# A perceiver-like block on one core: dense feed-forward norms pipelined by chunk, expert up-projection turned round, routing pipelined over its groups

## What was changed

It has three parts.

- Dense feed-forward and scan. The scale, the shift and the bias row after the first norm, and the scale and shift after the second, are done by GpSimd. The second norm, the add to X and the moments for the scan's norm are taken chunk by chunk, one chunk behind the matmuls, with the root on ScalarE per chunk. The diagonal matrices of the convolution have a buffer of their own and are built at the start of the feed-forward. In the scan the product u = delta * xc and the two splits of B and C move from VectorE to GpSimd.
- Expert tile loop. The up-projection takes 128x128 blocks of W1 as the stationary operand and the transposed rows as the moving one, so the hidden values come out transposed; the 4 transposes per tile and VectorE's bias add are gone. VectorE copies the tile's W1 and b1 (128x516) into one of 4 buffers, two tiles ahead, and ScalarE adds the bias in its activation, now 4 instructions of 128x128 per tile.
- Routing. Four tiles are transposed into one bank and copied out by one instruction; the normed rows and transposes of the next group are issued before the ranks of this one; the rows of each group have their own buffer, so no group waits for an earlier scatter; the loops over groups are unrolled.

The core of the diff:

```diff
+            def root(act, c):
+                act.wait_ge(Z["var_ready"], c + 1)
+                nc.scalar.activation(fnt[:, 1, :], fnt[:, 0, :], ACT.Sqrt).then_inc(Z["root_ready"], 1)
+            def scale_shift(pool, c):
+                x = X1[:, tiles(c), :]
+                pool.wait_ge(Z["n2_ready"], c + 1)
+                nc.gpsimd.tensor_tensor(x, x, rows("ln2_g"), ALU.mult)
+                pool.drain()
+                nc.gpsimd.tensor_tensor(x, x, rows("ln2_b"), ALU.add).then_inc(Z["y_ready"], 1)
...
                 def prepare(c, q):
-                    x = x1s[:, q, :, :]
+                    if not (isinstance(c, int) and c < 2):
+                        dve.wait_ge(Z["x1_ready"], c - 1)
+                        dve.wait_ge(Z["tr_done"], c - 1)
                     for k in range(TPC):
-                        normalised(X1, TPC * c + k, x1s[:, q, k, :])
...
-                    nc.vector.tensor_tensor(x, x, rows("ln1_b"), ALU.add).then_inc(Z["x_ready"], 1)
-                    dve.drain()
-                    nc.vector.tensor_tensor(X1[:, bass.ds(TPC * c, TPC), :], x, rows("b2"), ALU.add)
-                    dve.drain()
-                def chunk(c, q):
-                    if not is_last(c):
-                        prepare(c + 1, 1 - q)
-                    zs = X1[:, bass.ds(TPC * c, TPC), :]
+                        last = normalised(X1, TPC * c + k, x1s[:, q, k, :])
+                    last.then_inc(Z["n1_ready"], 1)
+                def at(v, c):
+                    return v[:, bass.ds(c, 1), :, :].rearrange("p a r k -> p (a r k)")
+                def add_up(c, q):
+                    zs = X1[:, tiles(c), :]
+                    dve.wait_ge(Z["x1_ready"], c + 1)
                     dve.wait_ge(Z["down_done"], c + 1)
                     nc.vector.tensor_tensor(zs, zs, PS[:, DN[q], :].rearrange("p (k d) -> p k d", d=D), ALU.add)
...
+                def correct(c):
+                    dve.wait_ge(Z["root_ready"], c + 1)
+                    correct_root(dve, lambda k: fnt[:, k, :], at(frstd, c)).then_inc(s("F_moments"), 1)
+                    dve.drain()
+                def second_norm(c):
+                    for k in range(TPC):
+                        one = lambda v: v[:, bass.ds(c, 1), 0, k:k + 1].rearrange("p a k -> p (a k)")
+                        x = tile_of(X1, TPC * c + k)
+                        last = nc.vector.tensor_scalar(x, x, one(fmean), one(frstd), ALU.subtract, ALU.mult)
+                    last.then_inc(Z["n2_ready"], 1)
+                def close(c):
+                    dve.wait_ge(Z["y_ready"], c + 1)
+                    x = X[:, tiles(c), :]
+                    nc.vector.tensor_tensor(x, x, X1[:, tiles(c), :], ALU.add)
+                    dve.drain()
+                    for k in range(TPC):
+                        nc.vector.bn_stats(fst[:, bass.ds(c + 1, 1), 1, k, :].rearrange("p a s -> p (a s)"),
+                                           tile_of(X, TPC * c + k))
+                def chunk(c, q):
+                    if not isinstance(c, int) or c + 2 < CHUNKS:
+                        prepare(c + 2, q)
+                    if not is_first(c):
+                        correct(c - 1)
+                        second_norm(c - 1)
+                    add_up(c, q)
+                    if not is_first(c):
+                        close(c - 1)
+                    moments(c)
                 prepare(0, 0)
-                chunks(dve, chunk)
-                moments_vector(dve, "F2")
-                def close(c, q):
-                    x = x1s[:, q, :, :]
-                    dve.wait_ge(Z["g_done"], c + 1)
-                    nc.vector.tensor_tensor(x, x, rows("ln2_b"), ALU.add)
-                    dve.drain()
-                    xr = X[:, bass.ds(TPC * c, TPC), :]
-                    nc.vector.tensor_tensor(xr, xr, x, ALU.add)
-                    dve.drain()
-                    for k in range(TPC):
-                        take_stats(X, TPC * c + k)
-                def open_(c, q):
-                    for k in range(TPC):
-                        last = normalised(X1, TPC * c + k, x1s[:, q, k, :])
-                    last.then_inc(Z["n_done"], 1)
-                open_(0, 0)
-                def chunk2(c, q):
-                    dve.drain()
-                    if not is_last(c):
-                        open_(c + 1, 1 - q)
-                    close(c, q)
-                chunks(dve, chunk2)
+                prepare(1, 1)
+                nc.vector.memset(fst[:], 0.0)
+                for m in range(HALVES):
+                    for k in range(DCONV):
+                        nc.vector.tensor_scalar(convd[:, m, k, :], ident[:], convw[:, m, k:k + 1], None, ALU.mult)
                 dve.drain()
+                chunks_peeled(dve, chunk)
+                correct(CHUNKS - 1)
+                second_norm(CHUNKS - 1)
+                close(CHUNKS - 1)
+                moments(CHUNKS)
+                correct(CHUNKS)
...
+                    x = x1s[:, q, :, :]
+                    pool.wait_ge(Z["n1_ready"], c + 1)
+                    nc.gpsimd.tensor_tensor(x, x, rows("ln1_g"), ALU.mult)
+                    pool.drain()
+                    nc.gpsimd.tensor_tensor(x, x, rows("ln1_b"), ALU.add).then_inc(Z["x_ready"], 1)
+                    pool.drain()
+                    nc.gpsimd.tensor_tensor(X1[:, tiles(c), :], x, rows("b2"), ALU.add).then_inc(Z["x1_ready"], 1)
                 def chunk(c, q):
-                    pool.wait_ge(Z["n_done"], c + 1)
-                    x = x1s[:, q, :, :]
...
-                    flat = lambda x: x[:, q, :, :].rearrange("p m n -> p (m n)")
-                    nc.vector.tensor_tensor(flat(u), flat(delta), flat(xc), ALU.mult)
-                    dve.drain()
...
                     for n in range(DSTATE):
                         dve.wait_ge(Z["bb_done"], DSTATE * c + n + 1)
+                        if n == 0:
+                            dve.wait_ge(Z["u_ready"], c + 1)
                         bx = PS[:, B_X:B_X + HALVES, :]
...
+                def inputs(c, q):
+                    pool.wait_ge(Z["delta_ready"], c + 1)
+                    flat = lambda x: x[:, q, :, :].rearrange("p m n -> p (m n)")
+                    nc.gpsimd.tensor_tensor(flat(u), flat(delta), flat(xc), ALU.mult).then_inc(Z["u_ready"], 1)
+                front = ((11, split1), (12, split2), (14, inputs))
+                table = {n: [(False, step)] for n, step in front}
+                table[0] = [(False, norms)]
+                table[LAG - 1] = [(True, gated)]
...
                 norms(0, 0)
+                feed["scale_shift"](pool, CHUNKS - 1)
+                for _, step in front:
+                    step(0, 0)
                 chunks(pool, chunk)
...
-            B_T, B_UP, B_TZ, B_DN, B_LG, B_RK = (0, 1), (2, 3), (4, 5), (6, 7), (2, 3), (4, 5)
+            B_T, B_UP, B_DN, B_LG, B_RK = (0, 1), (2, 3, 4, 5), (6, 7), (2, 3), (4, 5)
...
-                    for k in range(GT):
-                        t = GT * g + k
-                        pe.wait_ge(Z["xn_ready"], base["xn_ready"] + t + 1)
-                        nc.tensor.transpose(PS[:, B_T[k % 2], 0:P], XN[:, par, 0, k, 0:D], ident[:]
-                                            ).then_inc(Z["tr_done"], 1)
-                        pe.wait_ge(Z["xT_ready"], base["xT_ready"] + t + 1)
-                        nc.tensor.matmul(PS[:, B_LG[par], k * EXPERTS:(k + 1) * EXPERTS], gxT[:, k % 2, :],
-                                         W["gate"][:], start=True, stop=True).then_inc(Z["lg_done"], 1)
...
+                    for h in range(PARTS):
+                        i = PARTS * g + h
+                        pe.wait_ge(Z["xn_ready"], base["xn_ready"] + i + 1)
+                        if i >= 2:
+                            pe.wait_ge(Z["xT_ready"], base["xT_ready"] + i - 1)
+                        for k in range(TPC):
+                            last = nc.tensor.transpose(PS[:, B_T[h], k * P:(k + 1) * P], XN[:, g, 0, TPC * h + k, 0:D],
+                                                       ident[:])
+                        last.then_inc(Z["tr_done"], 1)
+                    for h in range(PARTS):
+                        i = PARTS * g + h
+                        pe.wait_ge(Z["xT_ready"], base["xT_ready"] + i + 1)
+                        for k in range(TPC):
+                            at = (TPC * h + k) * EXPERTS
+                            last = nc.tensor.matmul(PS[:, B_LG[g % 2], at:at + EXPERTS],
+                                                    gxT[:, h, k * P:(k + 1) * P], W["gate"][:], start=True, stop=True)
+                        last.then_inc(Z["lg_done"], 1)
+                def ranks(g):
                     pe.wait_ge(Z["oh_ready"], base["oh_ready"] + g + 1)
...
-                with pe.Fori(0, GROUPS // 2) as i:
-                    for par in range(2):
-                        group(2 * i + par, par)
+                logits(0)
```

(120 more changed lines are left out.)

216 lines of the change are left out of this document (116 added, 100 removed).

## The program it belongs to

```python
# layer 0
x = x + cross_attention_with_dense_ffn(norm(x), context)   # ends with the lines below
#   x1  = layernorm(query + attn_out, ln1_g, ln1_b)
#   ffn = gelu(x1 @ W1 + b1) @ W2 + b2          # 128 -> 512 -> 128
#   out = layernorm(x1 + ffn, ln2_g, ln2_b)
x = x + selective_scan(norm(x))                 # 256 channels, 16 states
x = x + experts_U(norm(x))                      # top 2 of 8, relu
# layer 1
x = x + cross_attention(norm(x), context)
x = x + self_attention(norm(x))
x = x + experts_V(norm(x))                      # top 1 of 8, gelu

# an expert layer, for each row and each expert e chosen for it
logits = xn @ Wg (+ gate_b);  weight, e = top_k(logits)
y_e = act(xn @ W1[e] + b1[e]) @ W2[e] + b2[e]   # 128 -> 512 -> 128
out = sum over chosen e of weight * y_e
```

## The kernel as it stood

| what | before |
|---|---|
| median of 3 runs (lowest to highest) | 2196.97 us (2187.75 to 2204.83) |
| the profiled execution, its span | 2190.79 us, 2188.9 us |
| TensorE matmul busy | 1712.5 us (78%) |
| VectorE busy | 1372.6 us (63%) |
| ScalarE busy | 885.2 us (40%) |
| GpSimd busy | 699.0 us (32%) |
| mean granted TensorE clock, share of full speed | 0.882 |
| chain that ended last, share of the span | PE 58%, DVE 23%, issue 6%, DVEq 4%, POOL 3% |

### Profiler output for the unedited kernel

The page is one execution under the profiler, slowest core; times in us unless marked ns, Lnnn a source line. Parts: engine busy times, 40 slices in busy tenths (PEclk is TensorE's granted clock), DMA queues, the critical chain, the costliest instruction groups (busy, mean ns, idle before and its releaser), DMA issues.

```text
span 2188.9 us, 54913 instructions
## 1 busy us (share of the span) xinstructions
PE 1712.5 (78%) x20019; PEld 1072.3 (49%) x20052; DVE 1372.6 (63%) x2454; ACT 885.2 (40%) x1862; POOL 699.0 (32%) x468
## 2 busy tenths in 40 slices
PE   2999997438877877887653899489999799975496
PEld 1777765213323332332232677356666466654374
DVE  4666665658899999999733444555555466653233
ACT  2555544236556655655321233134333333331132
POOL 0111100106665655565547233211111122313332
PEclk9999998768889988988955999799999899995698
DMA  4000030000000000000001111300001200000113
GB/s 123 16 14 17 14 130 0 0 0 0 1 0 0 0 0 0 0 0 0 0 27 60 49 49 50 101 17 14 14 14 50 90 2 0 0 2 21 44 50 100
DMA packets 81508, 58.78 MB, mean 27 GB/s; under 512 B 12797, under 2 KB 74101, under 8 KB 81168
## 3 DMA queue, kind: packets, MB, share of 16 engines
q1 hardware_dynamic: 73728, 42.89, 6.9%
q0 software_dynamic: 6656, 12.70, 1.7%
q10 hardware_dynamic: 1040, 2.10, 0.4%
HBM read 41.80 MB, written 16.89 MB: 27 GB/s over the span
## 4 chain that ended last, share of the span: by engine, by line
PE 58%; DVE 23%; issue 6%; DVEq 4%; POOL 3%; ACT 2%; DMA 2%; POOLq 1%; SPq 0%; ACTq 0%
DVE hs L1285 10%; PE PS L474 6%; PE PS L1465 5%; DVE PS L1279 5%; PE PS L1484 4%; PE PS L511 3%; PE PS L479 3%; PE PS L518 3%; PE PS L1077 3%; PE PS L501 2%; PE PS L1474 2%; POOL rows_by_expert L1716 2%; PE PS L432 2%; PE PS L528 2%; DVEq L1281 2%
## 5 line engine op out<-in xcount | busy, mean ns | idle before, releaser
L1320 POOL TENSOR_TENSOR hC<-hs,Cb 128x1024 f32<-128x1024 f32 x128 | 320.1, 2501 | 276.9 <-DVE hs L1285 262.9
L811 POOL TENSOR_TENSOR qexp<-qT,mask 128x512 f32<-128x512 f32 (+1 forms) x96 | 127.4, 1328 | 730.9 <-DVE qT L616 457.3
L1285 DVE TENSOR_TENSOR_SCAN hs<-dA,PS 128x1024 f32<-128x1024 f32 x128 | 292.7, 2286 | 20.4 <-issue 19.9
L1077 PE MATMUL PS<-hC,ident 128*128 128x512 f32 x512 | 288.3, 692 | 13.3 <-POOL hC L1320 9.9
L628 DVE TENSOR_REDUCE negm<-PS 128x8 bf16<-128x1024 f32 (+1 forms) x160 | 195.0, 1219 | 57.1 <-PE PS L432 52.4
L1174 ACT ACTIVATE dA<-delta,Aneg 128x504 f32<-128x504 f32 x256 | 167.9, 705 | 29.1 <-DVE delta L1243 28.7
L1077 PEld LDWEIGHTS PS<-hC,ident 128*128 128x128 f32 x512 | 109.4, 220 | 137.4 <-issue 108.7
L773 ACT ACTIVATE pT<-PS 128x512 f32<-128x512 f32 x192 | 107.4, 595 | 164.6 <-PE PS L479 102.9
L1279 DVE TENSOR_TENSOR PS<-u,PS 128x1024 f32<-128x1024 f32 x128 | 157.1, 1227 | 23.3 <-PE PS L1089 10.7
L1669 DVE TENSOR_TENSOR zs<-PS,b1b 128x512 f32<-128x512 f32 x112 | 77.4, 692 | 122.6 <-PE PS L1465 116.5
L474 PE MATMUL PS<-qexp,kT 32*128 32x256 f32 x1024 | 144.9, 400 | 3.7 <-ACT pT L770 1.6
(11 more groups left out here) (267 smaller groups left out, 3388.4 us busy)
## 6 DMA issues: line engine op xcount, KB each, us to landing
ctxb<-in_ctx SPq DMA_DIRECT2D x64, 128.0 KB, 2.1
E_W<-in_ffn_W SPq DMA_DIRECT2D x32, 256.0 KB, 5.2
xin<-rows_by_expert SPq DMA_DIRECT2D x112, 65.0 KB, 1.8
b1b<-in_ffn_b SPq DMA_DIRECT2D x2, 2048.0 KB, 9.7
yb<-rows_by_token_U SPq DMA_DIRECT2D x16, 256.0 KB, 4.2
yb<-rows_by_token_V SPq DMA_DIRECT2D x8, 256.0 KB, 3.8
out<-X SPq DMA_DIRECT2D x8, 256.0 KB, 3.9
rows_by_expert<-XN,idx_g POOLq DMA_INDIRECT x96, 2.3
```

Of the source, the lines that this page charges most:

```text
L811: nc.gpsimd.tensor_tensor(qexp[:, p, 0:QN].rearrange("p (b h q) -> p b h q", b=BPT, h=HG), qT[:, p, :].rearrange("p (b q) -> p b q", b=BPT ...
L1077: last = nc.tensor.matmul(PS[:, B_Y[m], :], ident[:], hC[:, n % NX, m, :], start=n == 0, stop=n == DSTATE - 1)
L1285: nc.vector.tensor_tensor_scan(hs[:, n % NH, :, :].rearrange("p m n -> p (m n)"), dA[:, n % NA, :, :, :].rearrange("p m b q -> p (m b q)") ...
L1320: nc.gpsimd.tensor_tensor(hC[:, n % NX, :, :], hs[:, n % NH, :, :], Cb[:, n % 2, :].unsqueeze(1).to_broadcast([P, HALVES, CHUNK]), ALU.mul ...
```

## On the chip

Change in run time: -5.7%.

The changed kernel takes 2069.36 us, the median of 4 runs (2067.47 to 2074.72), against 2193.37 us for the kernel before, timed beside it (2187.75 to 2204.83). The ratio is 0.9432, with a 95% interval of 0.9388 to 0.9477, so it is 124 us faster. The span of the profiled execution is 2067.1 us, against 2188.9 us.

A forecast was written before the change was run, and what follows sets the result against it. Different stages had different bounds: VectorE before and in the scan, TensorE in U's tile loop, GpSimd's scatters in U's routing, latency in V's. 44 - 7 + 12 + 39 + 3 + 14 = 105 us off gave 2092 us, range 2055 to 2125 us.

The forecast's parts named there:

- The second norm hidden behind the matmuls: Between dense feed-forward and scan: with second norm and moments taken chunk by chunk only the last chunk stays, 44 us off.
- Fuller chunks in the feed-forward: Dense feed-forward: more work on VectorE and GpSimd and a root with table loads on ScalarE, 7 us back over eight chunks.
- The scan: Scan chunks, bound by VectorE: it loses u and two splits in seven chunks, some 20 us, counted as 12 us.
- The price I took: Scan: u at 1.23 us alone and two smaller splits, in seven chunks some 20 us of VectorE's time.
- that discount: Scan: GpSimd takes the moved work late in each chunk, so some 20 us were counted as 12 us.
- The tile loops: Expert tile loops, U's bound by TensorE: no transposes and a slightly cheaper up-projection, 0.35 us a tile, 39 us over 112 tiles.
- U's routing: Routing in U: nearly bound by GpSimd's 64 scatters, 62.65 us busy plus issue gaps, so only about 3 us gained.
- V's routing: Routing in V: bound by latency between VectorE, TensorE and ScalarE; four groups gain some 3.5 us each, 14 us.
- The way to the slower side that was named: GpSimd's passes slow VectorE in feed-forward and delay scan states, expert loop turns to VectorE: about 2230 us; slower, chance 0.02.
- The other half of that way: Expert tile loop: its pace turns from TensorE to VectorE's copy and its waits, helping use up the gains; no separate size.

## Review

### Why the prediction came out right, and which of its terms did not

The time fell by 124 us, from 2193.37 to 2069.36 us, and the forecast was 105 us, to 2092 us. It fell because four stretches that bound their stages were shortened. The main cause is the expert tile loops, which cost TensorE less per tile: they are 50.6 us of the 121.8 us between the two profiled spans, and with this part of the change alone the kernel was 48 us faster. The scan's VectorE queue lost two splits and a product, 30.7 us in the trace; with the splits put back the kernel took 24 us more, with the product put back 7.5 us more. The second norm no longer stands between feed-forward and scan, which is 26 us net in the trace. V's routing, pipelined, gives 18.5 us more there. The last two are read from the traces alone: no run undoes them by themselves, but with the tile loops changed alone their stages kept their length to within 0.4 us. The parts of the forecast, one by one:

- **The second norm hidden behind the matmuls: 44 us forecast, 43.7 us measured.** TensorE's idle time ahead of the scan went from 49.1 to 5.4 us.
- **Fuller chunks in the feed-forward: 7 us given back forecast, 17 us measured.** From the first transposes to the end of the last down-projection the stage grew from 73.6 to 91.0 us. The step that failed is the size of this term. I had counted VectorE's passes at their undisturbed length and looked for the extra in ScalarE's root and table loads. Leaving the root and its loads out changed nothing in the whole (ratio 0.9433 against 0.9432) and took 2.2 us off the stage in the trace. Leaving GpSimd's two passes behind the norm out took 11 us off it. VectorE's queue sets the chunk. It waits 1.25 us in each chunk for those passes. Besides, its products of 128x8 take 1.2 us beside another pass of GpSimd and 0.17 us otherwise, and the four operations of its second norm take up to 2.1 us instead of 1.1 us together. All stretched operations together add about 13 us to its queue; no run shows what the stage is worth without them.
- **The scan: 12 us forecast, 31 us measured.** This is the largest miss. Two steps failed. The price I took was that of the scan's front, where GpSimd is idle, and there the first split took 0.69 us. In the chunks it started 0.03 us behind GpSimd's product of 2.35 us and took 2.86 us, the median of its eight instances. And of the some 20 us that I counted I took off 8 us, because GpSimd does the work late in each chunk; nothing of that discount shows. With the two splits back on VectorE the kernel took 2093.3 us, 24 us more, of which 20.5 us are in the scan, and the long split was back; at its short length it would have been 10 us. With the product back the scan took 11.7 us more. The Trainium skill, in "SBUF — State Buffer", section "SBUF: two separate sides", says why: a VectorE operation with two SBUF inputs, or in a 2-port perf mode, and a GpSimd operation that reads SBUF share one pair of ports, whoever comes first holds it for its whole instruction, and the other waits fully. The traces agree with that rule in both orders. Behind the product the split took 2.86 us, where 2.35 and 0.69 us one after the other would end 3.01 us after its start. Where the split came first, by 0.04 us, it kept its 0.69 us and the product took 2.87 us. The 128x8 products beside a pass of 1.26 us end within 0.03 us of its end.
- **The tile loops: 39 us forecast, 50.6 us measured.** The reason was right, and 0.35 us a tile was U's number only: U came from 2.55 to 2.18 us, and V, in its steady part, to 1.89 us, 0.66 us less. The terms that I named, 0.44 us for the transposes of the hidden values and 0.06 us for the up-projection, make about 0.5 us, of which I took 0.35 us without a reason. What I left out is the down-projection: in V 1.08 us passed on average from its start to the next up-projection's before, gaps included, and 0.90 us now. U kept the smaller gain because VectorE took the pace over: without the multiplication by the gate weight U's tile also ran in 1.90 us, and its loop and sum were 16.6 us shorter.
- **U's routing: 3 us gained forecast, 1 us lost measured.** GpSimd's 64 scatters are the bound and take 83 us before and 82 us after. What differs is when the first one starts, and that is 2.3 us later after the start of the scan's last projection (31.0 us instead of 28.7 us). The likely reason is that the next group's rows and transposes now stand in front of the first group's ranks; no run tests it.
- **V's routing: 14 us forecast, 18.5 us measured.** It has half the scatters and was bound by latency, and each of four groups was to gain 3.5 us. From one group's scatters to the next's went from 19.1 to 14.7 us, and the last group's scatters, with no group's rows prepared behind them, follow those of the third at once. The first ones start 1.7 us later, as in U.

The misses partly cancel. The feed-forward and U's routing came out 14 us worse than forecast, and the scan, the tile loops and V's routing 35 us better, so the total is nearer the forecast than its terms are.

The way to the slower side that was named, GpSimd's new passes slowing VectorE, is real. In the feed-forward the wait for GpSimd's two passes behind the second norm is worth 11 us. In the scan the change moved work out of exactly that conflict, which outweighed it. The other half of that way, a tile loop whose pace VectorE sets, came true for U and kept some 17 us of gain back.

### What to carry to other kernels

Price an operation by its instances inside the loop that is to be shortened, and look at what the neighbouring engine did at that instant: a row of the same line in the prologue can be a quarter of it. When VectorE and GpSimd both work on SBUF in step, the small operations are the ones worth moving or merging, since each can cost the rest of the other engine's pass: here those with two inputs from SBUF, and the one-input ones of the norm as well, but not the passes of the statistics, which kept their 0.87 us beside a pass of GpSimd. When a loop's bound engine gets relief, look at the next one in the same loop before multiplying the gain by the number of turns, as U's and V's tiles show.

### What the runs showed of the hardware

I had not expected a product of 128x8 to take 1.21 us, seven times its 0.17 us, in a trace line that shows no wait: the time until GpSimd's pass ends is counted as busy time of the waiting operation. So VectorE's busy share in the feed-forward overstates its work. Nor had I expected, when I made the forecast, that two table loads per chunk on ScalarE, 2.56 us, would cost nothing measurable (2067.96 against 2069.36 us without them); the first falls into the wait for VectorE, and without the second VectorE still came late.
